# Keys of three sequences and one query made during the recurrence; attention's run-in, the first sequence's start and the last LayerNorm groups reordered

**Profiler page.** One profiled execution on the slowest core, in us unless ns is written; L12 is line 12 of the kernel. 1 busy time (PEld: TensorE's weight loads), 2 busy tenths in 40 slices (PEclk: granted clock), 3 DMA queues, 4 the chain that ended last, 5 costly groups with the idle time before them and its releaser, 6 DMA issues. The chain is left out here.

```text
span 1998.9 us, 32649 instructions
## 1 busy us (share of the span) xinstructions
PE 1636.6 (82%) x9596; PEld 1051.6 (53%) x9597; DVE 1476.7 (74%) x2428; ACT 1077.1 (54%) x2427; POOL 1263.2 (63%) x938
## 2 busy tenths in 40 slices
PE   5778777877887877764479989988399999999996
PEld 4445444444444444431356666655288555555685
DVE  3699999999999999999568878886332444444487
ACT  3677777778777777774135444444121333333324
POOL 0789889889989898888456888883400333333300
PEclk9799989899999999986689999999599999999998
DMA  5554555444445455550436754441180222222262
GB/s 158 117 126 108 127 127 128 111 102 114 102 104 127 116 118 127 127 123 5 137 95 165 202 174 143 137 136 63 67 310 20 85 84 87 84 84 87 71 258 85
DMA packets 176727, 236.99 MB, mean 119 GB/s; under 512 B 24459, under 2 KB 112142, under 8 KB 174511
## 3 DMA queue, kind: packets, MB, share of 16 engines
q1 hardware_dynamic: 159278, 200.51, 37.6%
q0 software_dynamic: 9888, 27.80, 3.9%
q10 hardware_dynamic: 7424, 7.00, 1.2%
HBM read 170.83 MB, written 65.90 MB: 118 GB/s over the span
## 5 line engine op out<-in xcount | busy, mean ns | idle before, releaser
L271 POOL TENSOR_TENSOR inject<-dx_n,bc_n 128x2048 f32<-128x2048 f32 x128 | 579.8, 4541 | 140.0 <-DMA dx_n<-dup_rows 93.9
L404 ACT ACTIVATE ps_h<-delta_n,a_neg 128x256 f32<-128x256 f32 x1024 | 425.2, 462 | 123.9 <-DVE hc L540 89.3
L527 DVE TENSOR_TENSOR_SCAN ps_h<-ps_h,inject 128x1024 f32<-128x1024 f32 x160 | 365.7, 2286 | 23.1 <-ACT ps_h L404 23.1
L1159 ACT ACTIVATE expT<-ps_t 128x512 f32<-128x512 f32 x256 | 148.4, 596 | 188.7 <-PE ps_t L1587 188.3
L1269 DVE TENSOR_REDUCE neg_max<-ps_s 128x2 f32<-128x512 f32 x256 | 172.1, 680 | 79.6 <-PE ps_s L1576 76.7
L527 DVE TENSOR_TENSOR_SCAN h_pool<-ps_h,inject 128x1024 f32<-128x1024 f32 x96 | 218.5, 2276 | 13.4 <-POOL inject L271 13.4
L280 POOL TENSOR_TENSOR h_pool<-h_pool,bc_n 128x1024 f32<-128x1024 f32 x96 | 226.5, 2360 | 0.0
L2280 PE MATMUL ps_uh<-arena,s_xT 128*128 x440 | 210.4, 601 | 5.1 <-issue 5.0
L540 DVE TENSOR_TENSOR hc<-ps_h,bc_n 128x1024 f32<-128x1024 f32 x160 | 195.7, 1223 | 5.9
L2123 DVE TENSOR_TENSOR s_gate<-ps_uh,arena 128x512 f32<-128x512 f32 x110 | 76.1, 692 | 138.8 <-PE ps_uh L2280 138.8
L1992 POOL DMA_INDIRECT token_results<-e_y,e_y_row x56 | 54.7, 977 | 162.1 <-DVE e_y L2136 161.8
(11 more groups left out here) (270 smaller groups left out, 3383.1 us busy)
## 6 DMA issues: line engine op xcount, KB each, us to landing
delta_n<-dup_rows SPq DMA_DIRECT2D x128, 256.0 KB, 4.5
dx_n<-dup_rows SPq DMA_DIRECT2D x128, 256.0 KB, 7.2
bc_n<-bc_rows SPq DMA_DIRECT2D x64, 256.0 KB, 4.5
xg<-slot_rows SPq DMA_DIRECT2D x110, 136.0 KB, 2.1
Qs<-q_rows SPq DMA_DIRECT2D x192, 64.0 KB, 2.6
Ks<-k_rows SPq DMA_DIRECT2D x192, 64.0 KB, 2.5
arena<-token_results SPq DMA_DIRECT2D x8, 1536.0 KB, 17.9
dup_rows<-delta SPq DMA_DIRECT2D x32, 256.0 KB, 5.3
```

The source lines that it names most:

```text
L271: nc.gpsimd.tensor_tensor(inject[:, at:at + 2, :, :], dx_n[c // 2][:, None, :, c % 2, :].to_broadcast([P, 2, JB, L]), bc_n[b % 2][:, 0, nq ...
L404: last = nc.scalar.activation(ps_h[k % 2][:, j, :], delta_n[c // 2][:, j, c % 2, :], ACT.Exp, scale=a_neg[:, c, nq, j:j + 1])
L527: nc.vector.tensor_tensor_scan(out.rearrange("p j t -> p (j t)"), ps_h[k % 2][:, :, :].rearrange("p j t -> p (j t)"), inject[:, k % RING, ...
L1159: nc.scalar.activation(expT[:, h % (2 * HG), :, :], ps_t[h % 2][:, :, :], ACT.Exp).then_inc(h_exp, 1)
```

**Old kernel.**

| profiled execution | value |
|---|---|
| its own time | 2000.68 us |
| its span | 1998.9 us |
| busy TensorE / VectorE / ScalarE / GpSimd | 82% / 74% / 54% / 63% of the span |

**Reference program.**

```python
# 1. a state-space recurrence over the 256 tokens (E=512 channels, N=16 states)
x = resid * rsqrt(mean(resid**2) + EPS) * norm_w
skip, x = x @ skip_w.T, x @ in_w.T
x = silu(causal_conv1d(x, conv_w) + conv_b)
delta = softplus(x @ Wd1.T @ Wd2_w.T + Wd2_b);  Bm, Cm = x @ WB.T, x @ WC.T
h = exp(delta[:, :, None] * A) * h + (delta * x)[:, :, None] * Bm     # per token
y = (sum_n(h * Cm) + x * W_D) * silu(skip) @ out_w.T + resid
# 2. cross-attention on a second input ctx, 16 heads of 16
q, k = rope(x), rope(ctx)
Q, K, V = q @ Wq.T + bq, k @ Wk.T + bk, ctx @ Wv.T + bv
out = softmax(Q K^T / sqrt(16)) V @ Wo.T + bo
# 3. top-3 of 15 routed experts plus one shared expert, GEGLU, then the last LayerNorm
```

**Modification.** The first load of x is cut from eight row tiles to two, followed by six and then the other 24 of the 32, and part of the first sequence's work is reordered (the skip projection's second half behind the convolution; `delta` and `dx` spread in halves). GpSimd rotates and splits the K of sequences 0 to 2 ahead of its first `inject`, with TensorE projecting them between the softplus matmuls; their inputs lie in buffers that the recurrence uses later. The Q of sequence 0 is turned, rotated, projected and split around the last steps of the recurrence. Attention then begins with the stacks of sequence 0 and has one round of run-in (round -1) in place of four, and the split of `bo` moves into round 0. In the last phase the LayerNorm groups of 16, 12, 2 and 2 tiles become 16, 8, 4, 2 and 2, and their statistics, roots and rows are reordered. The class `SharedExpert` moves and loses an index.

```diff
+            for dst, src in ((conv_w[:, :, :], dram["conv_w"]), (w_D[:, :], dram["W_D"])):
+                sp.dma_start(dst, src).then_inc(w_first, 16)
+            for dst, src in ((w_db[:, :, :], dram["db_wT"].rearrange("(c p) r -> p c r", p=P)),
+                             (w_d2[0:ZK - 1, :], dram["Wd2T"][0:ZK - 1, :]),
+                             (w_d2[ZK - 1:ZK, :], dram["Wd2T"][ZK - 1:ZK, :]),
                              (a_log[:, :, :, :], dram["A_log"]),
                              (sel[:, :], dram["sel"])):
                 sp.dma_start(dst, src).then_inc(w_loaded, 16)
+            sp.dma_start(X[:, NEXT, 0:D], x_t[:, NEXT, :]).then_inc(x_next, 16)
             sp.wait_ge(w_loaded, 16 * W_LATER)
+            for dst, src in ((k_cos, dram["cosT"].rearrange("(c p) t -> p c t", p=P)),
+                             (k_sin, dram["sinT"].rearrange("(c p) t -> p c t", p=P)),
+                             (ctx_rows[0], dram["ctxT"][0].rearrange("(c p) t -> p c t", p=P)),
+                             (k_w, dram["WkT"].rearrange("(c p) e -> p c e", p=P)),
+                             (qk.bk[:, :], dram["bk"]),
+                             (qk.bq[:, :], dram["bq"]),
+                             (ctx_rows[1], dram["ctxT"][1].rearrange("(c p) t -> p c t", p=P)),
+                             (ctx_rows[2], dram["ctxT"][2].rearrange("(c p) t -> p c t", p=P))):
+                sp.dma_start(dst, src).then_inc(qk.got, 16)
             for q in range(1, 4):
                 part = slice(q * NT // 4, (q + 1) * NT // 4)
                 sp.dma_start(X[:, part, 0:D], x_t[:, part, :]).then_inc(x_in, 16)
...
                 sp.wait_ge(bc_saved, 16 * (b + 1))
+                if b == 1:
+                    sp.wait_ge(qk.k_saved, 16 * AHEAD)
...
+            def spread_chunk(to, which, c, done):
+                for m in range(MB):
+                    sp.dma_start(to[m * EB:(m + 1) * EB, :, c, :],
+                                 dup_dram[0, which, 0].rearrange("(j e) r -> e j r", j=JB)[:, :, c * L:(c + 1) * L]
+                                 ).then_inc(done, 16)
+
...
+                    sp.wait_ge(delta_saved, 16)
+                    spread_chunk(delta_n[0], 0, 0, delta_first)
+                    sp.wait_ge(dx_saved, 16)
+                    spread_chunk(dx_n[0], 1, 0, dx_first)
+                    spread_chunk(delta_n[0], 0, 1, delta_dup[0])
+                    spread_chunk(dx_n[0], 1, 1, dx_dup[0])
+                else:
+                    spread_delta(b, 0)
+                    spread_dx(b, 0)
                 save_delta(b, 1)
                 save_dx(b, 1)
+                if b == 0:
+                    sp.wait_ge(qk.kr_made, AHEAD)
+                    sp.wait_ge(qk.p_k, AHEAD)
                 spread_delta(b, 1)
                 spread_dx(b, 1)
+                if b == 0:
+                    for n in range(AHEAD):
+                        sp.wait_ge(qk.k_split, n + 1)
+                        sp.dma_start(qk.k_dram[n], k_parts[n].rearrange("p c a t -> p (c a t)")
+                                     ).then_inc(qk.k_saved, 16)
+            sp.wait_ge(out_done, B - 1)
+            for dst, src in ((q_cos, dram["cosT"].rearrange("(c p) t -> p c t", p=P)),
+                             (q_sin, dram["sinT"].rearrange("(c p) t -> p c t", p=P)),
+                             (q_w, dram["WqT"].rearrange("(c p) e -> p c e", p=P))):
+                sp.dma_start(dst, src).then_inc(qk.got, 16)
+            sp.wait_ge(qk.q_split, 1)
+            sp.dma_start(qk.q_dram[0], q_parts.rearrange("p c a t -> p (c a t)")
+                         ).then_inc(qk.q_saved, 16)
 
         @block.gpsimd
         def _(g):
...
+                if p == 0:
+                    g.wait_ge(dx_first, 16 * MB)
...
                 at = 2 * p % RING
+                if p == 0:
+                    for n in range(2):
+                        nc.gpsimd.tensor_tensor(inject[:, n, :, :], dx_n[0][:, :, 0, :],
+                                                bc_n[0][:, 0, n:n + 1, :].to_broadcast([P, JB, L]),
+                                                ALU.mult).then_inc(s_inject, 1)
+                    return
...
+            def rope(to, value, other, cos, sin, done, n):
+                nc.gpsimd.tensor_tensor(to, value, cos, ALU.mult)
+                for c in range(DC):
+                    last = nc.gpsimd.tensor_tensor(other[:, c, :], value[:, 1 - c, :], sin[:, c, :], ALU.mult)
+                link(last)
+                nc.gpsimd.tensor_tensor(to, to, other, ALU.add).then_inc(done, n)
+
+            def split_k(n):
+                g.wait_ge(qk.kb_made, n + 1)
+                value = k_rows[n]
+                link(nc.gpsimd.tensor_copy(k_parts[n][:, :, 0, :], value))
+                link(nc.gpsimd.tensor_tensor(value, value, k_parts[n][:, :, 0, :], ALU.subtract))
+                link(nc.gpsimd.tensor_copy(k_parts[n][:, :, 1, :], value))
+                link(nc.gpsimd.tensor_tensor(value, value, k_parts[n][:, :, 1, :], ALU.subtract))
+                nc.gpsimd.tensor_copy(k_parts[n][:, :, 2, :], value).then_inc(qk.k_split, 1)
+
+            g.wait_ge(pads_set, 3)
+            g.wait_ge(qk.got, 16 * 8)
+            for n in range(AHEAD):
+                if n:
+                    g.wait_ge(qk.kr_made, n)
+                rope(k_roped[n], ctx_rows[n], rope_b, k_cos, k_sin, qk.kr_made, 1)
+            for n in range(AHEAD):
+                split_k(n)
+            g.wait_ge(qk.k_split, AHEAD)
             for p in range(LEAD):
                 make_injects(p)
             for p in range(B * ITERS // 2):
...
                 for k in (2 * p, 2 * p + 1):
                     if by_pool(k):
                         weigh(k)
+            g.wait_ge(f_xnT, B + 1)
+            g.wait_ge(f_sp, B * 2)
+            g.wait_ge(qk.got, 16 * 11)
+            rope(q_roped, q_turned, q_rope_b, q_cos, q_sin, qk.roped, 2)
 
         @block.scalar
         def _(act):
...
             root(FIRST, 0)
             act.wait_ge(rstd_made, 1)
             norm_x(0)
-            act.wait_ge(w_first, 16 * 2)
+            act.wait_ge(w_first, 16 * W_FIRST)
             scale_xT(0)
             act.wait_ge(w_loaded, 16 * W_LATER)
-            nc.scalar.activation(a_neg[:, :, :, :], a_log[:, :, :, :], ACT.Exp).then_inc(exp_a, 1)
+            nc.scalar.activation(a_neg[:, :, :, :], a_log[:, :, :, :], ACT.Exp).then_inc(root_made, 1)
             for hf in range(2):
                 take_xin(0, hf)
-            for hf in range(2):
-                take_skip(0, hf)
+            take_skip(0, 0)
+            root(NEXT, 1)
             silus(0)
+            act.wait_ge(rstd_made, 2)
             norm_x(1)
             take_db(0)
-            for hf in range(2):
-                softplus_exp(0, hf)
-                softplus_log(0, hf)
+            softplus_exp(0, 0)
+            softplus_log(0, 0)
+            take_k(0)
+            softplus_exp(0, 1)
+            softplus_log(0, 1)
             take_delta(0, 0)
+            take_k(1)
             take_delta(0, 1)
-            root(REST, 1)
+            take_k(2)
+            root(REST, 2)
             scale_xT(1)
-            act.wait_ge(a_made, 1)
+            act.wait_ge(diag_made, A_MADE)
+            act.wait_ge(f_skip_raw, 2)
+            act.wait_ge(qk.kb_made, AHEAD)
             make_decay(0)
             make_decay(1)
...
             last.then_inc(diag_made, 1)
-            v.wait_ge(exp_a, 1)
+            v.wait_ge(w_loaded, 16 * W_LATER)
+            nc.vector.tensor_scalar(w_d2[:, :], w_d2[:, :], 0.5, None, ALU.mult).then_inc(diag_made, 1)
+            v.wait_ge(root_made, EXP_A)
             nc.vector.tensor_scalar(a_neg[:, :, :, :], a_neg[:, :, :, :], -1.0, A_LEAST, ALU.mult,
-                                    ALU.min).then_inc(a_made, 1)
-            mean_square(REST, 1)
+                                    ALU.min).then_inc(diag_made, 1)
+            mean_square(NEXT, 1)
+            refine(NEXT, 1)
+            mean_square(REST, 2)
 
             def make_dx(b, hf):
                 n, at = b * 2 + hf, slice(hf * 2, hf * 2 + 2)
...
             make_dx(0, 0)
             make_dx(0, 1)
-            refine(REST, 1)
+            refine(REST, 2)
+            v.wait_ge(qk.kr_made, AHEAD)
+            v.wait_ge(qk.p_k, AHEAD)
             for k in range(B * ITERS):
...
             gate(B - 1, EC - 1)
+            v.wait_ge(qk.q_made, 1)
+            v.wait_ge(s_inject, inject_count(B * ITERS - 1))
+            v.wait_ge(s_hc, hc_count(B * ITERS - 1))
+            chain = Chain(v, init_chain, 18, 4)
+            chain.link(nc.vector.tensor_copy(q_parts[:, :, 0, :], q_rows))
+            chain.link(nc.vector.tensor_tensor(q_rows, q_rows, q_parts[:, :, 0, :], ALU.subtract))
+            chain.link(nc.vector.tensor_copy(q_parts[:, :, 1, :], q_rows))
+            chain.link(nc.vector.tensor_tensor(q_rows, q_rows, q_parts[:, :, 1, :], ALU.subtract))
+            chain.close()
```

(193 more changed lines are left out.)

451 lines of the change are left out of this document (225 added, 226 removed).

**Predicted.** The prediction took three serial stretches to be touched: the start, the recurrence's end with attention's run-in, and the kernel's end. Its terms, -5.5 + 3 - 24 - 3.5 = -30, gave 1976 us, range 1965 to 1989.

**Outcome.** Run time went down by 1.4%.

The kernel after takes 1974.8 us, the median of four runs (1973.39 to 1983.4), against 2005.44 us for the kernel before beside it (2004.53 to 2005.96): a ratio of 0.9857 with a 95% interval of 0.9828 to 0.9885, about 30 us less. The profiled execution took 1974.27 us with a span of 1972.1 us; the one of before lies at the fast end of its kernel (2000.68 us), so the two spans differ by only 26.8 us.

What follows compares the result with a forecast made beforehand.

Steps and rivals of the forecast that it cites:

- Run-in: From the output projection to the hand-over of the first half's row maxima in attention: hand-over put 24 us earlier.
- the later Q work: Attention's run-in: the later Q work now lies between the row maxima and returns some 6 us.
- Start: Start of the recurrence: data arrive several microseconds sooner, first scan near 60.5 instead of 66.02, 5.5 us gained.
- The K chain: GpSimd before its first product: three K cost about 27 us; inputs landing at 25 to 30 free it at 52 to 57.
- the step from there to 60.5: GpSimd free at 52 to 57, first product halved, so the first scan starts near 60.5.
- the step that what is gained at the start is kept: Between the three touched stretches, the recurrence's steps and attention's rounds keep their work.
- Q projection ahead of the output projection: Recurrence's end on TensorE: half of the output projection's 16 matmuls' 5.76 us, 3 us lost.
- Last stretch: End of the kernel: 4 tiles instead of 12 normalised before the next root, combination takes some back, 3.5 us gained.
- The feared way to a slower kernel: K inputs queue behind x, land at 50 us; recurrence starts 15 us late, attention waits: 2012 us; slower given 0.03.

**Why the prediction was right, and where its terms were off.**

The main cause is the run-in of attention, the stretch before its rounds become regular. From the last normalised row of the recurrence to the fifth sequence's first exponential, where the rounds are regular, the kernel before takes 153.4 us and the kernel after 131.5, which is 21.9 us less. With the split of bo moved alone it is 149.9 us, and with every part but the early K and Q 149.6; so about 18 us of the 21.9 are the early K and Q (with the short run-in that they allow), and about 3.5 the split of bo, in single executions that scatter by up to 3 us here. No run separates the early K from the early Q. They give 4.0 us back ahead of the run-in: the last row of the recurrence ends at 957.65 us with them and at 953.68 without (1.6 us by a later first scan, 1.7 within the recurrence, 0.6 by the Q projection at its end).

In time, the kernel without them (everything else of the change kept) takes 1986.91 us against 1974.8, which is 12 us, and adding them to the split of bo brought 9.6; so they bring 9 to 12 us net. The reordered start alone is worth as much, 12 us (1993.38 against 2005.53), and of the whole change's 9.5 us at the first scan only 3.1 reach the recurrence's last gate; its sequences hand the rest back, as told below. The split of bo alone took 1999.76 and the LayerNorm groups alone 2002.42. The parts add up in time: 12.2 us for the start, 15.4 for the early K and Q with the split of bo (1987.47 against 2002.87) and 3.1 for the groups make 30.7, where the whole change brought 30.6; each of these is uncertain by 2 us or more, so the agreement is closer than the runs can show.

The prediction named 1976 us as a sum of four terms, within 1.2 us of what came. The terms:

- **Run-in, forecast 24 us earlier: measured 21.9.** The mechanism was right: K and Q of sequence 0 stood ready in DRAM, so the first row maximum came 11.3 us behind the last row (957.65 to 968.97) and not 39.0 (959.97 to 998.97). What was missed lies behind the hand-over of the first maxima (the first half of the heads, passed to GpSimd), which itself came 26.7 us earlier, or 24.4 against the recurrence's last row. From there to the first exponential it takes 15.1 us in place of 10.2, because on TensorE the second Q projection and the scores stand ahead of the turn (the transposition) of the maxima:

```profile
983.34 3.40 PE L1863 MATMUL ps_m<-rope_a,wq 128*128 128x256 f32 x8 [2.33 <-DVE rope_a L1611]
...
987.71 0.27 PE L1894 MATMUL ps_m<-ident_bf,n_parts 128*24 128x128 bf16 x2 [0.54 <-issue]
```

  In this timeline of the kernel after the maxima's parts are made at 981.72 and turned at 987.71, 6.0 us later, while the projection first waits 2.33 us for VectorE's rotation and then takes 3.40 us. In the kernel before the same step takes 1.2 us (1008.40 to 1009.56), and from the turn to the first exponential both take 7.7 to 7.8 us. The prediction had the later Q work give back some 6 us ahead of the hand-over; 4.9 came back, behind it. Part of that returns within the first rounds, which leaves 21.9.

- **Start, forecast 5.5 us earlier: measured 9.5 at the first scan, but 3.1 at the last gate of the recurrence.** This term was mis-sized twice. The first scan came at 56.48 us and not 60.5. The K chain (GpSimd's rotations and splits of the early K) was well foreseen: three K on GpSimd were put at 27 us from inputs landing at 25 to 30, so done at 52 to 57, and they ended at 53.91. The rotations began sooner, at 21.66 us, rotations and splits took 12.1 and 14.8 us (27 in all, as put), and between them GpSimd waited 5.4 us for the first projected K from ScalarE, which the prediction did not have. The step from there to 60.5 is what was too long: half of the 4.6 us between the first product and the first scan of before, added to 52 to 57, gives 54.3 to 59.3, and 2.5 us were measured.

  Then the step that what is gained at the start is kept failed. From the first scan to the last gate of the recurrence (the last write of its gated output) it takes 889.4 us, where before it takes 882.9. Sequence 0 gives back 2.4 us of that (58.84 us against 56.40). Of these 1.6 came without any K or Q too (58.03 us with the start, the split of bo and the groups together; kernels with the start of before took 55.0 to 56.4, so this share is not sharp), and the scaling of bq on VectorE costs 0.87: the scan behind it starts 4.34 us after its predecessor in place of 3.47. Sequence 2 gives back another 3.1 us, behind a saved delta that landed 2.1 us late, which every execution with early K and Q showed at that sequence. This is not a cost of the early K and Q alone: three kernels without them lose 2.3 to 2.8 us at sequence 9 in the same way. The last 1.0 us lies in sequences 6, 8 and 14. With the start reordered and no K or Q made ahead, 9.3 us of 12.0 were left at the last gate.

- **Q projection ahead of the output projection, forecast 3 us lost: measured 0.6.** From the last gate to the output projection's end it takes 6.5 us in place of 5.9. The 8 matmuls of the Q projection took longer than the 3 us feared, 3.65 us, but the 16 behind them took 3.62 us in place of 5.76, and the first of the 8 ran before the last gate was done. The windows of before (over the output projection) and of after (over the Q projection, then the output projection) tell why; the columns are the stretch, its length, the busy time of PE, PEld, DVE, ACT and POOL, the granted clock, the DMA share and GB/s:

```profile
949.10:954.90 5.80, 5.75 (x16) 4.41 (x16) 0.01 (x1) 0.00 (x0) 0.00 (x0) 0.64 0.00 0
```

```profile
945.30:948.80 3.50, 3.50 (x13) 2.85 (x10) 0.43 (x1) 0.00 (x0) 0.00 (x0) 0.52 0.00 0
948.80:952.40 3.60, 3.60 (x17) 2.84 (x15) 2.40 (x5) 0.84 (x2) 0.00 (x0) 1.00 0.00 0
```

  TensorE, which had worked in pieces in the recurrence (2.47 us busy in the 7.3 us ahead), runs the Q projection at 0.52 of full speed, nearly all of it at its 1.2 GHz level, and the output projection wholly at 1.00, its 2.4 GHz level; before, the output projection itself began at the lower level and averaged 0.64. All eight profiled executions agree: the output projection took 5.62 to 6.15 us in the five without a Q projection ahead of it and 3.62 to 3.81 us in the three with one. The added matmuls brought the clock up for those that count. The Trainium skill, "TensorE: Matmul & The Clock Gate", section "What's actually happening", says that the gate grants one of these two levels by how busy the array has lately been; the trace agrees, with 0.52 behind idle pieces and 1.00 behind steady work.

- **Last stretch, forecast 3.5 us earlier: measured 4.0.** With the LayerNorm groups alone it went from 10.4 to 6.4 us, the same as in the kernel after. Between the regular rounds and this stretch 1.4 us were lost on the way (24.2 us earlier at the fifth sequence's first exponential, 22.8 at the end of the last matmul); this is within the scatter, since another profiled execution of the kernel after gained 1.6 us there, and kernels in which that part is unchanged differ by up to 4 us.

At the last row of the recurrence the forecast terms add up to 2.5 us earlier (5.5 less 3), and 2.3 were measured (959.97 to 957.65): a larger gain at the start, a recurrence that handed most of it back, and a Q projection that cost almost nothing cancelled one another. The sum was right there by luck, the run-in and the last stretch by mechanism. Together the stages give 26.8 us (2.3, 21.9 and 4.0 less 1.4), which is the difference of the two spans; the rest of the 30.6 is that the profiled execution of before was a fast one of its kernel, so the agreement within 1.2 us is in part luck too. The feared way to a slower kernel, K inputs landing at 50 us, did not come about: GpSimd began to rotate at 21.66 us.

**What to carry to other kernels.**

Work moved into an engine's idle time is free only as long as the wait beside it is longer: the K chain ended 3.1 us ahead of dx while dx came at 60 us, and it ended last, 1.8 us behind the landing of dx, once the start had been reordered. A gain at the head of a long pipelined loop has to be followed to the loop's end, sequence by sequence, before it is counted. Where an added matmul stands just ahead of a critical one on an idle TensorE, the clock that it brings up belongs in the sum.

**What the runs showed of the hardware that was not expected.**

The same 16 matmuls took 5.76 us behind a TensorE that had worked in pieces (granted clock 0.64) and 3.62 us behind 3.65 us of steady matmuls (1.00).

In every one of the eight traces three of the fifteen saves of `delta` that start a sequence's spread (sequences 1 to 15) landed late, 2.3 to 4.4 us behind their issue in place of 2.0 to 2.1. Without early K and Q these were the saves for sequences 4, 9 and 15, with them those for 2, 8 and 14. In all 24 of them a 16 KB packet of the queue that the profile calls q8, instruction, which takes 0.9 to 1.8 us, lay between issue and landing; in none of the 96 others did one. So the lateness goes with these packets, and a program that has other instructions ahead meets them at other saves; no run moved one to prove it. The cost was from nothing (all three in the kernel before, 2.3 to 3.2 us behind the issue) to 3.1 us (sequence 2 of the kernel after, 4.2 us behind), and not by the lateness alone: 3.4 and 3.7 us cost 2.6 and 1.1 us in two of the executions.
